# Context stage of a fused block on one core: lag loop with its side work in another order, second-half gating and token table on GpSimd

## What was changed

The order of the side work in the lag loop is another on every engine. `split(2)` and `split(3)` follow unit 0 instead of units 2 and 3. The token table and the gated inputs of the second half are computed by GpSimd instead of VectorE; for the table ScalarE first adds 0.5 to the sigmoid. `crossing` goes in two groups of 16 products, each as soon as its half of HB is there, instead of four groups of 8 that wait for all of HB. Two of the four `soma` products are in each half of the loop instead of all in the first. Units 11 to 28 hold the crossings, gates and mixed products some units earlier than before; the variances of chunks 0 and 1 are in the loop. Behind the loop both gates stand ahead of the transposes back, and the three transposes of the feed-forward weights stand together. The small scales of both attentions are computed while VectorE would wait for the pooling scores, instead of at the start of attention and in it.

```diff
         at = mk("attn", "zeroed", "qk_ps", "v_ps", "qk", "v_act", "v_dve", "s_ps", "biased", "maxed", "shifted", "exped", "recip",
                 "normed", "probT", "o_ps", "o", "y_ps", "y", "scales", "emd")
         c2 = mk("ctx", "decay", "centred", "aw_ps", "aw", "z_ps", "z", "h1_ps", "h1", "mod_ps", "mod", "mod_split", "wg_ps", "wg",
-                "gated", "mt_ps", "mt", "tab", "gtk_ps", "gtk", "st_ps", "hb", "cr_ps", "cross", "soma_ps", "soma", "lag_ps",
+                "gated", "gated_late", "mt_ps", "mt", "tab", "gtk_ps", "gtk", "st_ps", "hb", "cr_ps", "cross", "soma_ps", "soma", "lag_ps",
                 "prod", "added", "gate_ps", "gate", "somagate", "out_ps", "sq", "var", "rstd", "y", "y_ps", "yt", "bT_ps")
         ff = mk("ffn", "w", "wT_ps", "wT", "amax", "max_ps", "gmax", "scale", "hq", "up_ps", "copied",
                 "magic", "gint", "sig", "product", "uint", "o", "down_ps", "x")
...
             pool.memset(GROW, 0.0).then_inc(a["zeroed"], 1)
             pool.memset(A2, 0.0).then_inc(a["zeroed"], 1)
             pool.memset(lnhalf, -0.5).then_inc(a["zeroed"], 1)
+            pool.memset(one_half, 0.5).then_inc(a["zeroed"], 1)
             pool.memset(pow_tiles[:, LAGS - 1, P:TW], 1.0).then_inc(a["zeroed"], 1)
             pool.memset(V_ALL, 0.0).then_inc(at["zeroed"], 1)
 
             pool.wait_ge(a["power0"], 1)
-            pool.wait_ge(a["zeroed"], 7)
+            pool.wait_ge(a["zeroed"], 8)
             for lag in range(1, LAGS):
                 pool.tensor_scalar(pow_tiles[:, LAGS - 1 - lag, :], pow_tiles[:, LAGS - lag, :], alpha, None, ALU.mult)\
                     .then_inc(a["powers"], 1)
...
             link(dve.tensor_reduce(pcnt, m3, AX.X, ALU.add))
             link(dve.tensor_scalar(NEGM, MASK, 1.0, NEG, ALU.subtract, ALU.mult))
 
+            attention_scales_dve(dve, 0)
+            attention_scales_dve(dve, 1)
             dve.wait_ge(a["score_ps"], CH)
             sc3 = SC.rearrange("p (t s) -> p t s", t=TILES)
             ps3 = bank(4, 4).rearrange("p (t q s) -> p t q s", t=TILES, q=4)
...
 
         def attention_dve(dve, i):
             s, past, w = at, passed[i], AW[i]
-            if i == 0:
-                attention_scales_dve(dve, 0)
-
             def scores(j):
                 for n in range(2):
                     dve.wait_ge(s["s_ps"], past["s_ps"] + 2 * j + n + 1)
...
                         dve.wait_ge(s["probT"], past["probT"] + j - 2)
                     scores(j)
                 if j == 0 and i == 0:
-                    attention_scales_dve(dve, 1)
                     ctx_weights_dve(dve)
                     ffn_weight_steps_dve(dve)
                 if j == 0 and i == 1:
...
         YL, GATE, SOMAG = GATED, MOD, WG
         nvar, nstd = cols(TILES), cols(TILES)
         wmean = cols(1)
+        one_half = cols(1)
 
         def halves(t):
 
...
 
             def first_halves(p):
 
-                pe.wait_ge(c2["gated"], 2 * p + 2)
-                if p:
-                    pe.wait_ge(c2["soma"], 3)
+                pe.wait_ge(c2["gated"], 2) if p == 0 else pe.wait_ge(c2["gated_late"], 2)
+                pe.wait_ge(c2["hb"], 2 * p)
                 for k in range(4):
                     at_g = (2 * p + k // 2) * CT + (k % 2) * P
                     ins = pe.transpose(bank(7)[:, k * P:(k + 1) * P], GATED[:, at_g:at_g + P], K["ident"])
...
                 pe.wait_ge(c2["gtk"], p + 1)
                 pe.wait_ge(c2["wg"], CH)
                 if p:
-                    pe.wait_ge(c2["soma"], CH)
+                    pe.wait_ge(c2["soma"], 2)
                     pe.wait_ge(c2["cross"], 1)
                 for k in range(4):
                     q = slice((4 * p + k) * P, (4 * p + k + 1) * P)
...
                                         tile_position=(32 * i, 0))
                 ins.then_inc(c2["st_ps"], 1)
 
-            def crossing(p, k):
-                pe.wait_ge(c2["hb"], 2 * p + 2)
-                for i in range(4):
-                    at_h = (i * 4 + k) * P
-                    ins = pe.matmul(bank(4)[:, k * P + i * 32:k * P + i * 32 + 32], HB[:, at_h:at_h + P], GROW,
-                                    start=True, stop=True)
+            def crossing(p, n):
+                pe.wait_ge(c2["hb"], 2 * p + n + 1)
+                for k in range(4):
+                    for i in (2 * n, 2 * n + 1):
+                        at_h = (i * 4 + k) * P
+                        ins = pe.matmul(bank(4)[:, k * P + i * 32:k * P + i * 32 + 32], HB[:, at_h:at_h + P], GROW,
+                                        start=True, stop=True)
                 ins.then_inc(c2["cr_ps"], 1)
 
             def soma(c, to):
-                if c == 0:
-                    pe.wait_ge(c2["hb"], 2)
-                if c == 3:
-                    pe.wait_ge(c2["soma"], 1)
+                pe.wait_ge(c2["hb"], 2 * (c // 2) + 2)
                 pe.matmul(bank(to), W2["Wsoma"], chunk(X, c), start=True, stop=True).then_inc(c2["soma_ps"], 1)
 
             def gate(c, to):
                 pe.wait_ge(c2["added"], (LAGS - 1) * (c // 2 + 1))
                 pe.wait_ge(c2["cross"], c // 2 + 1)
-                if c < 2:
+                if c == 0:
                     pe.wait_ge(c2["hb"], 4)
+                elif c == 1:
+                    pe.wait_ge(c2["soma"], 3)
                 else:
                     pe.wait_ge(c2["prod"], UNITS_C)
                 pe.matmul(bank(to), W2["Wtemp"], chunk(T, c), start=True, stop=False)
...
                     pe.wait_ge(ff["wT"], n)
                 else:
                     pe.wait_ge(ff["w"], 1)
-                    pe.wait_ge(c2["gate"], 2)
+                    pe.wait_ge(c2["cross"], 2)
                 for k in range(FT):
-                    ins = pe.transpose(bank(6)[:, k * P:(k + 1) * P], piece(t_ffn, n * FT + k), K["ident"])
+                    ins = pe.transpose(bank(4)[:, k * P:(k + 1) * P], piece(t_ffn, n * FT + k), K["ident"])
                 ins.then_inc(ff["wT_ps"], 1)
 
             pe.wait_ge(l_ctx, 16)
...
                     z(2, 4)
                 if u == 2:
                     z(3, 5)
+                if u == 3:
+                    first_halves(0)
                 if u == 4:
-                    first_halves(0)
                     wg(2, 4)
                 if u == 5:
                     wg(3, 5)
                 if u == 8:
                     states(0)
-                if 12 <= u < 16:
-                    crossing(0, u - 12)
-                if 13 <= u < 17:
-                    soma(u - 13, (5, 6, 7, 5)[u - 13])
-                if u == 18:
+                if u in (11, 12):
+                    crossing(0, u - 11)
+                if u in (12, 13):
+                    soma(u - 12, (5, 6)[u - 12])
+                if u == 14:
                     first_halves(1)
-                if u == 20:
+                if u == 16:
                     states(1)
-                if 24 <= u < 28:
-                    crossing(1, u - 24)
-                if u == 25:
-                    gate(0, 5)
-                if u == 26:
-                    gate(1, 6)
-                if u == 29:
-                    mixed(0, 7)
-                if u == 30:
-                    pe.wait_ge(c2["gate"], 1)
-                    mixed(1, 5)
-            back(0, 7)
+                if u in (19, 20):
+                    crossing(1, u - 19)
+                if u in (20, 21):
+                    soma(u - 18, (5, 6)[u - 20])
+                if u == 23:
+                    gate(0, 7)
+                if u == 24:
+                    gate(1, 5)
+                if u == 27:
+                    pe.wait_ge(c2["soma"], CH)
+                    mixed(0, 6)
+                if u == 28:
+                    mixed(1, 7)
             gate(2, 0)
-            back(1, 5)
             gate(3, 1)
-            ffn_weights(0)
+            back(0, 6)
+            back(1, 7)
             mixed(2, 2)
             mixed(3, 3)
-            ffn_weights(1)
+            for n in range(3):
+                ffn_weights(n)
             back(2, 0)
-            ffn_weights(2)
             back(3, 1)
 
         def ctx_act(act):
...
                 act.activation(GTK[:, p * CT:(p + 1) * CT], bank(7), ACT.Copy).then_inc(c2["gtk"], 1)
 
             def cross(p):
-                act.wait_ge(c2["cr_ps"], 4 * p + 4)
+                act.wait_ge(c2["cr_ps"], 2 * p + 2)
                 act.activation(CROSS[:, p * CT:(p + 1) * CT], bank(4), ACT.Copy).then_inc(c2["cross"], 1)
 
             def soma(c, frm):
...
 
             def ffn_weights(n):
                 act.wait_ge(ff["wT_ps"], n + 1)
-                act.activation(wT[:, n * FT * P:(n + 1) * FT * P], bank(6)[:, 0:FT * P], ACT.Copy).then_inc(ff["wT"], 1)
+                act.activation(wT[:, n * FT * P:(n + 1) * FT * P], bank(4)[:, 0:FT * P], ACT.Copy).then_inc(ff["wT"], 1)
 
             act.wait_ge(c2["aw_ps"], 1)
             act.activation(AWT, bank(7)[:, 0:P], ACT.Copy).then_inc(c2["aw"], 1)
...
```

(89 more changed lines are left out.)

## The computation

```python
ctx = causal_ema(x, tau_ctx)                       # h[t] = alpha * h[t-1] + x[t]
wg = sigmoid(concat([x, ctx]) @ Wg.T + bg)
gated = x * wg
h1 = gelu(x @ Wn1.T + bn1)
mod = 0.5 + sigmoid(h1 @ Wn2.T + bn2)
traces = vmap(lambda tau, m: causal_ema(gated * m[..., None], tau))(tau_raws, moveaxis(mod, -1, 0))
blend_w = softmax(blend, axis=0)
temporal = einsum('dbtc,dc->btc', traces, blend_w)
gate = sigmoid(temporal @ Wtemp.T + btemp)
soma = gelu(x @ Wsoma.T + bsoma)
out = (soma * gate) @ Wout.T                       # then a layer norm over the features
```

## Where the time went without the edit

| | us |
|---|---|
| timed runs, median (lowest to highest) | 574.39 (571.46 to 575.68) |
| profiled execution, its own time | 576.61 |
| its span in the profile | 574.8 |
| TensorE busy / VectorE busy / ScalarE busy / GpSimd busy | 440.3 / 422.3 / 246.5 / 168.9 |

### Its profile

How to read it: one execution, slowest core, us unless ns; L and a number is a source line. 1 busy time by engine, 2 the same in 40 slices (tenths; PEclk the granted TensorE clock), 3 DMA queues, 4 the chain that set the end, 5 groups by cost and what they waited for, 6 DMA issues and landing times. The chain is left out here.

```text
span 574.8 us, 9777 instructions
## 1 busy us (share of the span) xinstructions
PE 440.3 (77%) x3438; PEld 342.2 (60%) x3438; DVE 422.3 (73%) x776; ACT 246.5 (43%) x410; POOL 168.9 (29%) x134
## 2 busy tenths in 40 slices
PE   2477677597899759505479777569999999999993
PEld 0165566465677544205236566458788887887882
DVE  6689989769534466597763889826878779779775
ACT  1149676262030234994605988313422224224220
POOL 6643534306628410000330355504021121111011
PEclk9779688599676779955588888669999999999998
DMA  8200000000000011111110222210000000000000
GB/s 323 97 1 2 1 1 1 3 1 0 2 0 1 1 32 42 47 46 41 46 42 26 58 62 62 57 39 1 1 1 1 1 2 0 1 21 1 18 20 18
DMA packets 20635, 16.05 MB, mean 28 GB/s; under 512 B 2288, under 2 KB 19056, under 8 KB 20208
## 3 DMA queue, kind: packets, MB, share of 16 engines
q1 hardware_dynamic: 20592, 15.48, 8.4%
HBM read 14.42 MB, written 1.05 MB: 27 GB/s over the span
## 5 line engine op out<-in xcount | busy, mean ns | idle before, releaser
L1442 ACT ACTIVATE arena<-PS,small 128x512 f32<-128x512 f32 x64 | 44.1, 689 | 115.3 <-PE PS L1367 115.3
L1382 PE MATMUL PS<-t_moe,arena 128*128 128x128 f32 x512 | 69.3, 278 | 1.3 <-DVE arena L1550 1.3
L1382 PEld LDWEIGHTS PS<-t_moe,arena 128*128 128x128 f32 x512 | 64.4, 191 | 8.4 <-DVE arena L1550 4.7
L1550 DVE SCALAR_TENSOR_TENSOR arena<-PS,t_moe,arena 128x512 f32<-128x512 f32 x64 | 48.0, 750 | 25.2 <-issue 19.2
L1570 DVE SCALAR_TENSOR_TENSOR arena<-PS,arena 128x128 f32<-128x128 f32 x192 | 53.7, 343 | 3.8 <-PE PS L1382 3.7
L498 POOL TENSOR_TENSOR arena<-arena,small 128x1024 f32<-128x1024 f32 x16 | 30.6, 1915 | 86.9 <-DVE small L532 51.0
L1365 PE MATMUL PS<-mod_high,powers 128*128 128x512 f32 x128 | 55.6, 434 | 0.0
L394 PE MATMUL PS<-arena 128*128 128x128 f32 x256 | 40.6, 325 | 16.5 <-ACT arena L451 16.5
L912 POOL TENSOR_TENSOR arena<-arena 128x960 f32<-128x960 f32 (+14 forms) x30 | 37.9, 1265 | 47.2 <-DVE arena L954 44.1
L394 PEld LDWEIGHTS PS<-arena 128*128 128x128 f32 x256 | 39.5, 238 | 20.3 <-ACT arena L451 15.9
L1367 PE MATMUL PS<-mod_high,powers 128*128 128x512 f32 x128 | 50.4, 394 | 0.0
(11 more groups left out here) (286 smaller groups left out, 970.3 us busy)
## 6 DMA issues: line engine op xcount, KB each, us to landing
chosen<-w_subject SPq DMA_DIRECT2D x64, 64.0 KB, 1.8
chosen<-w_category SPq DMA_DIRECT2D x64, 64.0 KB, 1.8
t_moe<-moe_w SPq DMA_DIRECT2D x1, 1625.5 KB, 13.4
X<-x_fm SPq DMA_DIRECT2D x1, 1024.0 KB, 6.8
chosen<-x_tm SPq DMA_DIRECT2D x1, 1024.0 KB, 8.8
out<-arena SPq DMA_DIRECT2D x4, 256.0 KB, 2.3
t_attn<-attn SPq DMA_DIRECT2D x2, 321.5 KB, 9.6
t_ffn<-ffn_w SPq DMA_DIRECT2D x1, 576.0 KB, 10.7
```

Source lines behind the costliest of these rows:

```text
L1382: ins = pe.matmul(to[:, t * P:(t + 1) * P], HH[u % 3][:, t * P:(t + 1) * P], w, start=k >= 2 or (k == 0 and t == 0), stop=k >= 2, skip_gro ...
L1442: act.activation(SB[u % 3], bank(2 + u % 2), ACT.Silu, bias=gbias[:, k:k + 1]).then_inc(mo["s"], 1)
L1550: dve.scalar_tensor_tensor(HH[u % 3], bank(u % 2), bias, SB[u % 3], ALU.add, ALU.mult).then_inc(mo["hh"], 1)
```

## Timing with the edit

Run time went down by 3.4%.

| | before | after |
|---|---|---|
| timed runs, median us (lowest to highest) | 572.92 (570.95 to 575.68) | 553.70 (551.82 to 556.27) |
| ratio | | 0.9664, 95% interval 0.9600 to 0.9728 |
| profiled execution, its own time and span, us | 576.61, 574.8 | 551.82, 550.0 |

The kernel became 3.4% faster, 19.2 us by the medians. The two profiled executions lie 24.8 us apart, more than the medians do: the one of before took longer than any of its timed runs. Its lag loop is not the odd part.

The account below looks back on a forecast made before the run. VectorE was taken to set the loop's pace until about 152 us, then TensorE at a low granted clock. Gains of 6 + 1.5 + 2 + 2 + 0.5, 12 us, gave 562.5 us, between 555 and 570 us.

Parts of the forecast that it names:

- VectorE paces TensorE early in the loop, about 6 us of waits to give back: Lag loop until about 152 us: over 9 us of VectorE work goes, TensorE gives back its waits, about 6 us.
- the crossings, soma and gate products are the same work in another order, so the new order gives 1 to 2 us: Lag loop's second half: no TensorE work is removed, but waits shrink by 1 to 2 us, counted as 1.5.
- the clock may give back 2 us: Lag loop: if it idles less, part of TensorE's low clock stretches may go too, counted as 2 us.
- the tail gives 3 us and returns 1 us: Behind the loop: unqueued gates and two early variances gain some 3 us; three weight transposes in a row return about 1.
- GpSimd can take about 5 us more: Lag loop: GpSimd takes on about 5 us, which fits because it mostly waited for VectorE.
- the attention scales give at most 1 us: Attention: VectorE waited another 2.54 us for TensorE behind the scales, so moving them gives at most 1 us, counted as 0.5.
- The way to the other side: Loop: clock falls earlier or longer, GpSimd holds up second-half transposes; gains lost, 3 us added, 577 us; over 1% slower 0.03.

Follow-up runs that it names:

- VectorE's relief alone: Kernel before with only splits 2 and 3 behind unit 0, token table and late gated inputs on GpSimd; 566.62 us, ratio 0.9878.

## Afterwards

### Why the prediction had the direction right and the size too small

**What was measured.** The change took 19.2 us off (572.9 to 553.7 us, ratio 0.9664). The forecast was 562.5 us, a gain of 12 us, with a range that began at 555 us.

**The main cause.** TensorE's granted clock in the lag loop. Before, it stood at the lower level (1.2 of 2.4 GHz) for two long stretches, 149.3 to 166.2 us and 176.5 to 190.2 us, and for 3 us from 142.5 us; after, only from 141.3 to 148.2 us. By the mean clocks of the two halves (0.78 and 0.73 before, 0.88 and 1.00 after) the loss to the low clock fell from 17.0 to 3.5 us. The loop as a whole became 17.5 us shorter, 70.3 to 52.8 us: TensorE was busy 12.7 us less with the same products, and its time without work fell by 4.8 us. Adding 18 useless products ahead of the first crossings in the kernel before, with nothing reordered, made the kernel 7 to 8 us faster (ratio 0.9864): the stretch of 17 us was gone, the first half of the loop took 5.5 us less and the second, where nothing was added, 2.7 us less. That shows that the clock follows what TensorE does, and that the clock alone is worth that much. For the second half's own stretch there is a profile only: 15 added products there kept the clock at 1.00 and that half took 26.7 us instead of 30.7 us, but the timed runs did not show a gain (ratio 0.9989, interval 0.9946 to 1.0032).

**Step: VectorE paces TensorE early in the loop, about 6 us of waits to give back.** Right. TensorE's time without work in the first half fell from 6.1 to 1.1 us. The late split, the VectorE instruction that separates off the low part of the modulation, fell from 2.33 to 0.69 us once it ran before GpSimd's additions. The Trainium skill's page "SBUF — State Buffer", section "Who interferes with whom", says that a VectorE instruction with two SBUF inputs contends with a GpSimd instruction that reads SBUF; this split has two, and the trace agrees. With VectorE's relief alone the kernel was 7 us faster (ratio 0.9878), all of it in the first half, 39.6 to 32.4 us. That this is close to 6 us is in part chance: only 4.0 us of the 7.2 came from waits, the rest came with a higher clock, for which the prediction had another term.

**Step: the crossings, soma and gate products are the same work in another order, so the new order gives 1 to 2 us.** This is the step that failed. With the new order, tail and scales, and VectorE's work as before, the kernel was 16 us faster (ratio 0.9719), and 11.0 us of that stood in the loop (70.3 to 59.3 us). The second half of the loop went from 30.7 to 23.6 us, with the time TensorE was not busy nearly the same (1.4 and 1.6 us). The waits inside that half, which were to shrink by 1 to 2 us, had no part in it. The same products do not mean the same time where the clock can halve. The prediction read the low clock off the trace (1.84 us for a group of crossings against 1.11 us) and then took it as given.

**Step: the clock may give back 2 us.** This term was mis-sized: it was about 13 us. It could have been bounded from the trace of before, since the three low stretches together are about 34 us, and half of that, 17 us, is lost while TensorE is the limit. Ahead of them stood waits of TensorE for VectorE: 2.64 us before the short one, 1.04 us and 0.90 us before the long one (the clock fell in the second of these), 0.35 and 0.90 us before the last. But in the changed kernel the clock fell at 141.3 us after waits of no more than 0.43 us, among crossings. The waits are thus not the whole of what sets a low stretch off, and the rest stays open.

**What in the order holds the clock.** At their early place, the crossings need to start when half of their input is there. With the crossings put back in four groups that wait for all of it, at nearly the same units of otherwise the changed kernel, TensorE waited 2.03 and 2.06 us ahead of them, the clock was low behind both waits, the halves took 33.2 and 32.1 us, and 12 to 14 us of the gain were gone (ratio 0.9904). That does not explain what the old order lost, since its crossings stood late, where their input was long there. Moving the second-half crossings late again, but in two groups, cost only 1.3 us of the second half, so the late place alone is not the cause either. Which of the other moves (grouping, gates, soma, transposes, states) carries how much of the second half in the kernel before was not run one by one and stays open.

**Step: the tail gives 3 us and returns 1 us.** Right in size: from the last lag product to the finished stage 17.4 us became 15.3 us, though in another way than told. The gates of chunks 2 and 3 no longer queue behind transposes, but the first now waits 2.08 us for GpSimd's last addition.

**Step: GpSimd can take about 5 us more.** Right. The table took it 2.42 us and the two gatings 1.28 and 1.27 us, and TensorE never waited for GpSimd in the loop. The wait of 2.08 us behind the loop is not the price of this: it was 2.08 us too with the table and the gatings back on VectorE. In both kernels GpSimd's 15 additions of the second half take 20.9 and 20.7 us of its 23.6 us, so little more can be won there before GpSimd sets the pace.

**Step: the attention scales give at most 1 us.** Right. Up to the first copy of v nothing is shown: kernels with the old scales began it between 39.6 and 41.0 us, those with the moved ones between 39.5 and 41.0 us. From that copy to the next group of copies the old kernels took 15.8 to 15.9 us and the new ones 15.2 us, 0.6 to 0.7 us less, as the second set of scales no longer stands between two score steps. The loop starts 3.4 us earlier in the changed kernel (120.4 instead of 123.8 us), but kernels with the old scales started it between 119.3 and 123.8 us and kernels with the moved ones between 118.8 and 121.3 us, so the rest is not shown to be the change's.

**The way to the other side** was that the clock falls earlier or for longer because the work is packed closer. The opposite happened: packed closer, TensorE kept the full clock for longer.

### What to carry to other kernels

Where TensorE is the limit, look at the granted clock of each stretch before calling a reordering free: the 17 us that this loop spent at half clock around its first crossings hid up to 8.5 us (an estimate, half of the stretch), and the waits ahead of it were of one to three microseconds. Let a consumer start on the first half of its input if that removes such a wait: here the start on half, together with the grouping in two, was worth 12 to 14 us, where the two waits themselves were 4.1 us. A few products that nobody reads, put where TensorE waits, are a cheap experiment that tells a lost clock from lost work; judge it by timed runs and not by one profile.

### What the runs showed of the hardware

TensorE's clock fell after short waits. In the kernel before it was at the lower level from about 149.3 us and from 176.5 us, after waits of 1.04 and 0.90 us ahead of the first and of 0.35 and 0.90 us ahead of the second; in the changed kernel it fell at 141.3 us, 21 us into the loop, with no wait over 0.43 us in between. In the kernel before it came back after 17.0 and 13.75 us, in which TensorE was busy for 16.25 and 13.60 us, for the most part with narrow products and small lags. An engine that the profile shows as busy can thus stand at the lower level. The Trainium skill's page "TensorE: Matmul & The Clock Gate" states in the section "What's actually happening" that the low clock is the default and activity releases it, and in "A second HAM failure mode: psum-queue depth-cycling" that short pauses between groups of matmuls can make the clock swing. The runs with added products agree with both: the clock was 1.00 from 140.5 to 167.7 us, around the first crossings, where the kernel before had 0.50, and 1.00 over 176.5 to 189.75 us instead of 0.50. If activity is read as the profile's busy time, the first statement does not hold by itself here: TensorE was busy for 13.60 of the 13.75 us at the lower level.

A gain in one stretch of one profile did not always show in the timed runs: with 15 added products the second half took 4 us less, and the ratio was 0.9989 with an interval of 0.4% to either side.
